# A two-layer graph attention kernel: joints written out, three masks, parts read in place, last sums in four banks, a new order at the turn

### What is the reference?

```python
h = jnp.maximum(_layernorm(x, axis=-1), 0.0)
x = x + _L0_gnn_ref(h, adj, W_proj, W_att, b_att)
h = jnp.maximum(_layernorm(x, axis=-1), 0.0)
x = x + _L1_gnn_ref(adj, h, W1, att_src1, att_dst1, b1, W2, att_src2, att_dst2, b2)

# first layer (a), 8 heads of 32: out = relu(softmax_j(mask(leaky_relu(s_i + d_j + b))) @ (h @ W_proj))
# second layer, two steps, leaky_relu, masked softmax over the sources, the diagonal is set:
#   h = elu(gat(h, W1, 4 heads of 128) + b1)      (b)
#   h =     gat(h, W2, 1 head of 256)  + b2       (c)
```

### What does the change do?

It does five things. (1) joints() no longer uses a loop: on every engine all joints are written out, with constants for the semaphore values. (2) There are three masks instead of two, picked by n % 3, and XN, XM, SUMS and T have buffers of their own beside REST and V0. (3) PARTS is gone: the high part is the upper 16 bits of each f32 in V0, read in place as bf16 with a step of two elements, the middle part likewise of REST; only the low part is written. high_parts and middle_parts on ACT are gone. (4) sums2 has a bank of its own for each of its four blocks, and the transposes of step b at the turn go to the two b_o banks instead of b_m and b_g; project1 and the sums take later uses of these banks. (5) The order is new around the turn: the mask is made and transposed ahead of sums2, mean_row stands within sums2, project1(1) ahead of all_lows, whose blocks stand one by one between other work; on DVE top_c and differences_c go ahead of outputs0(1), and statistics of the next graph go behind weights_b(0); on ACT mask_transposed goes ahead of normalize("b").

Places where only a count of a semaphore moves by one are left out of the diff.

```diff
         a_o = [bank("a_o0", 3, 7), bank("a_o1", 3, 7)]
         a_g = bank("a_g", 1 + H0, 1 + H0)
         b_banks = ctx.enter_context(nc.psum_tensor("b_banks", [P, 4 * 512], F32))
-        b_o = [Bank(b_banks[:, 512 * q:512 * q + 512], signal(f"b_o{q}_full", 3), signal(f"b_o{q}_free", 7))
+        b_o = [Bank(b_banks[:, 512 * q:512 * q + 512], signal(f"b_o{q}_full", 4), signal(f"b_o{q}_free", 8))
                for q in range(2)]
-        b_m = Bank(b_banks[:, 1024:1536], signal("b_m_full", 4 + H1), signal("b_m_free", 4 + H1))
-        b_g = Bank(b_banks[:, 1536:2048], signal("b_g_full", H1 + 3), signal("b_g_free", 2))
+        b_m = Bank(b_banks[:, 1024:1536], signal("b_m_full", 3 + H1), signal("b_m_free", 3 + H1))
+        b_g = Bank(b_banks[:, 1536:2048], signal("b_g_full", H1 + 2), signal("b_g_free", 1))
         b_c = [b_o[0], b_o[1], b_m, b_g]
         scores_c = b_banks[:].rearrange("p (b w) -> p b w", b=NB)[:, :, F2:F2 + 2]
 
...
         C0 = K0 + 1
         rest_store = sb("rest_store", [P, NB * H0 * 2 * C0])
         REST = rest_store[:].rearrange("p (b h u c) -> p b h u c", b=NB, h=H0, u=2)
-        XN = rest_store[:, 0:NB * D].rearrange("p (b d) -> p b d", b=NB)
-        XM = rest_store[:, NB * D:2 * NB * D].rearrange("p (b d) -> p b d", b=NB)
+        XN = sb("XN", [P, NB, D])
+        XM = sb("XM", [P, NB, D])
 
         v0_store = sb("v0_store", [P, NB * H0 * 2 * C0])
         V0 = v0_store[:].rearrange("p (b h u c) -> p b h u c", b=NB, h=H0, u=2)
-        SUMS = v0_store[:, 0:H0 * NB * C0].rearrange("p (h b c) -> p h b c", h=H0, b=NB)
-        T = v0_store[:, H0 * NB * C0:H0 * NB * (C0 + K0)].rearrange("p (h b c) -> p h b c", h=H0, b=NB)
+        SUMS = sb("SUMS", [P, H0, NB, C0])
+        T = sb("T", [P, H0, NB, K0])
+
+        def upper_halves(store):
+            return store[:].bitcast(BF16).rearrange("p (b h u c t) -> p b h u c t", b=NB, h=H0, u=2, t=2)[:, :, :, :, :, 1]
+
+        LOW = sb("LOW", [P, NB, H0, 2, C0], BF16)
+        HI, MID = upper_halves(v0_store), upper_halves(rest_store)
+        PARTS = (HI, MID, LOW[:])
         rows_w = {"a": sb("rows_w0", [P, KB, LO + H0]), "b": sb("rows_w1", [P, KB, LO + H1])}
         cols_w = sb("cols_w2", [P, FB, 2])
         rows_w_high = sb("rows_w1_high", [P, KB, LO + H1], F32R)
...
 
         X = [sb(f"X{p}", [P, NB, D]) for p in range(2)]
         ADJ = sb("ADJ", [P, NB, N], I32)
-        MASK = [sb(f"MASK{p}", [P, NB, N], BF16) for p in range(2)]
+        MASK = [sb(f"MASK{q}", [P, NB, N], BF16) for q in range(3)]
         MASKT = sb("MASKT", [P, NB, N], U8)
         X1 = [sb(f"X1{p}", [P, NB, D]) for p in range(2)]
         OUT = sb("OUT", [P, NB, F2])
...
         GS = {"a": sb("GS_a", [P, N], F32R), "b": sb("GS_b", [P, N], F32R)}
         RT = {"a": sb("RT_a", [P, N]), "b": sb("RT_b", [P, N])}
         SC = {t: sb("SC_" + t, [P, NB, (2 * LO if t == "a" else LO) + heads[t]]) for t in "ab"}
-        PARTS = sb("PARTS", [P, 3, NB, H0, 2, C0], BF16)
         SIGN = [sb(f"SIGN{q}", [P, NB, N], I8) for q in range(2)]
         HIGH = [sb(f"HIGH{q}", [P, NB, N], U8) for q in range(2)]
         NEGR = sb("NEGR", [P, NB, H0])
...
                 store(n)
             sp.wait_ge(s_out.sem, s_out.after(B - 1, 16))
 
-        def joints(engine, joint):
+        def joints(joint):
 
             joint(None, None, None, None, 0, 0)
             joint(None, None, 0, 0, 1, 1)
             joint(0, 0, 1, 1, 2, 0)
-            with engine.Fori(0, B // 2 - 2) as i:
+            for i in range(B // 2 - 2):
                 joint(2 * i + 1, 1, 2 * i + 2, 0, 2 * i + 3, 1)
                 joint(2 * i + 2, 0, 2 * i + 3, 1, 2 * i + 4, 0)
             joint(B - 3, 1, B - 2, 0, B - 1, 1)
...
 
             def rest(n):
 
-                pool.wait_ge(s_hi.sem, s_hi.after(n, 1))
-                pool.tensor_tensor(REST[:, 0:2], V0[:, 0:2], PARTS[:, 0, 0:2], ALU.subtract).then_inc(s_rest[0].sem, 1)
-
-            def low_part(n, half):
-                pool.wait_ge(s_mid.sem, s_mid.after(n, half + 1))
-                b = slice(2 * half, 2 * half + 2)
-                pool.tensor_tensor(PARTS[:, 2, b], REST[:, b], PARTS[:, 1, b], ALU.subtract).then_inc(s_lo.sem, 1)
+                pool.wait_ge(s_u.sem, s_u.after(n, 1))
+                pool.tensor_tensor(REST[:, 0:2], V0[:, 0:2], HI[:, 0:2], ALU.subtract).then_inc(s_rest[0].sem, 1)
+
+            def low_part(n):
+                pool.wait_ge(s_rest[0].sem, s_rest[0].after(n, 1))
+                pool.tensor_tensor(LOW[:, 0:2], REST[:, 0:2], MID[:, 0:2], ALU.subtract).then_inc(s_lo.sem, 1)
 
             def x_and_mean(n, p):
...
                                    bk.t[:].bitcast(BF16).rearrange("p (b i) -> p b i", b=2),
                                    ACT.Copy, scale=F8_ONE).then_inc(bk.free.sem, 1)
 
-            def high_parts(n, half):
-                act.wait_ge(s_u.sem, s_u.after(n, half + 1))
-                b = slice(2 * half, 2 * half + 2)
-                act.activation(PARTS[:, 0, b], V0[:, b], ACT.Copy).then_inc(s_hi.sem, 1)
-
-            def middle_parts(n, half):
-                act.wait_ge(s_rest[half].sem, s_rest[half].after(n, 1))
-                b = slice(2 * half, 2 * half + 2)
-                act.activation(PARTS[:, 1, b], REST[:, b], ACT.Copy).then_inc(s_mid.sem, 1)
-
             def all_lows(n, blocks):
                 if started(n) and blocks[0] == 0:
                     act.wait_ge(s_sums.sem, s_sums.after(n - 1, H0))
...
                         act.wait_ge(cst_b.sem, 2)
                     row_exps("b", nb, b_m, 2)
                 if A:
-                    mean_row(na)
+                    all_lows(na, (0, 1))
                     signs(na, 0)
-                    all_lows(na, (0, 1))
+                    all_lows(na, (2, 3))
                     signs(na, 1)
-                    all_lows(na, (2, 3))
-                if A:
                     signs(na, 2)
                     head_sums(na, 0)
                 for h in range(H1):
...
                     column_exps(nb)
                     for b in (3, 0, 1, 2):
                         values2(nb, b)
+                if NX:
+                    mask_transposed(nx)
                 if A:
                     normalize("b", na, X1[pa], range(NB))
                 if NX:
-                    high_parts(nx, 0)
-                if A:
-                    h_transposed("b", na, 0, b_m, 1)
-                    h_transposed("b", na, 1, b_g, 1)
-                if NX:
-                    mask_transposed(nx)
-                    high_parts(nx, 1)
-                    middle_parts(nx, 0)
-                    middle_parts(nx, 1)
-
-            joints(act, joint)
+                    mean_row(nx)
+                if A:
+                    h_transposed("b", na, 0, b_o[0], 1)
+                    h_transposed("b", na, 1, b_o[1], 1)
+
+            joints(joint)
 
         @block.vector
         def _(dve):
...
             def values0(n, half):
                 bk = a_o[half]
                 if half == 0:
+                    if started(n):
+                        dve.wait_ge(s_pv["a"].sem, s_pv["a"].after(n - 1, H0))
                     dve.tensor_copy(V0[:, :, :, 1, K0], SC["a"][:, :, 0:H0]).then_inc(s_den["a"].sem, 1)
                 dve.wait_ge(bk.full.sem, bk.full.after(n, 1))
                 for j in range(2):
...
 
             def rest(n):
 
-                dve.wait_ge(s_hi.sem, s_hi.after(n, 2))
-                if started(n):
-                    dve.wait_ge(s_lo.sem, s_lo.after(n - 1, 2))
-                dve.tensor_tensor(REST[:, 2:4], V0[:, 2:4], PARTS[:, 0, 2:4], ALU.subtract).then_inc(s_rest[1].sem, 1)
-
-            def low_part(n, half):
-                dve.wait_ge(s_mid.sem, s_mid.after(n, half + 1))
-                b = slice(2 * half, 2 * half + 2)
-                dve.tensor_tensor(PARTS[:, 2, b], REST[:, b], PARTS[:, 1, b], ALU.subtract).then_inc(s_lo.sem, 1)
+                dve.wait_ge(s_u.sem, s_u.after(n, 2))
+                dve.tensor_tensor(REST[:, 2:4], V0[:, 2:4], HI[:, 2:4], ALU.subtract).then_inc(s_rest[1].sem, 1)
+
+            def low_part(n):
+                dve.wait_ge(s_rest[1].sem, s_rest[1].after(n, 1))
+                dve.tensor_tensor(LOW[:, 2:4], REST[:, 2:4], MID[:, 2:4], ALU.subtract).then_inc(s_lo.sem, 1)
 
             def elu(n, h):
 
...
                     sums = bk.t[:, 0:2 * (F1 + 1)].rearrange("p (b c) -> p b c", c=F1 + 1)
                     inverse("b", n, 2 * h + half + 1, sums[:, :, F1], 2)
                     if h:
-                        dve.wait_ge(b_m.full.sem, b_m.full.after(n, 3 + h))
+                        dve.wait_ge(b_m.full.sem, b_m.full.after(n, 2 + h))
                     dve.tensor_tensor(Y[:, 2 * half:2 * half + 2, :], sums[:, :, 0:F1],
                                       rden["b"][:, 0:2].unsqueeze(2).to_broadcast([P, 2, F1]),
                                       ALU.mult).then_inc(bk.free.sem, 1)
...
                 if blocks[0] == 0:
```

(218 more changed lines are left out.)

21 lines of the change are left out of this document (10 added, 11 removed).

### What did one profiled run look like?

One profiled execution on the slowest core, in us unless ns is written; L12 is line 12 of the kernel. 1 busy time (PEld: TensorE's weight loads), 2 busy tenths in 40 slices (PEclk: granted clock), 3 DMA queues, 4 the chain that ended last, 5 costly groups with the idle time before them and its releaser, 6 DMA issues.

```text
span 1316.4 us, 32777 instructions
## 1 busy us (share of the span) xinstructions
PE 1151.4 (87%) x12272; PEld 979.9 (74%) x12464; DVE 999.5 (76%) x2298; ACT 814.2 (62%) x1474; POOL 547.8 (42%) x607
## 2 busy tenths in 40 slices
PE   4669899898989989898998989899898988989775
PEld 2548778696877869687786968778697877868665
DVE  5578687887878788787878878787887878778572
ACT  4746677565667757566775656677675657756221
POOL 1436345353534535353453536345353534535220
PEclk9869999999999999999999999999999999999897
DMA  5000010101101010110101011010101101000000
GB/s 171 18 33 18 2 49 18 49 18 34 34 2 49 18 50 18 33 34 2 50 18 49 18 34 34 3 48 18 50 18 33 34 9 42 2 17 2 6 12 16
DMA packets 27978, 38.23 MB, mean 29 GB/s; under 512 B 1456, under 2 KB 18992, under 8 KB 27824
## 3 DMA queue, kind: packets, MB, share of 16 engines
q1 hardware_dynamic: 27824, 36.05, 8.5%
HBM read 27.66 MB, written 8.39 MB: 27 GB/s over the span
## 4 chain that ended last, share of the span: by engine, by line
PE 29%; issue 21%; POOL 19%; DVE 17%; ACT 13%; POOLq 0%; DVEq 0%; DMA 0%; ACTq 0%
PE b_banks L1116 6%; ACT SIGN L480 5%; PE b_banks L1132 5%; PE a_o L1086 4%; POOL LOWS L359 4%; POOL v_store L364 3%; POOL GLOWS L361 3%; PE a_o L1100 3%; POOL rest_store L351 2%; PE b_banks L990 2%; PE b_banks L991 2%; POOL X L369 2%; PE b_banks L992 2%; DVE weights L781 2%; PE a_g L1063 1%
## 5 line engine op out<-in xcount | busy, mean ns | idle before, releaser
L480 ACT ACTIVATE SIGN<-a_g,NEGR 128x512 int8<-128x512 f32 x512 | 309.3, 692 | 31.5 <-PE a_g L1063 26.1
L1116 PEld LDWEIGHTS b_banks<-V,weights 128*128 128x128 f32 x2048 | 238.1, 192 | 3.8 <-issue 1.2
L1116 PE MATMUL b_banks<-V,weights 128*128 128x129 f32 x2048 | 239.0, 275 | 0.8 <-DVE V L752 0.8
L1100 PE MATMUL a_o<-PARTS,HIGH 128*128 128x66 bf16 x6144 | 210.3, 194 | 15.2 <-DVE HIGH L764 15.2
L1100 PEld LDWEIGHTS a_o<-PARTS,HIGH 128*128 128x128 fp8e4 x6144 | 198.6, 98 | 0.0
L781 DVE SCALAR_TENSOR_TENSOR weights<-b_banks,SC_b,MASK 128x512 f32<-128x512 f32 x256 | 174.2, 742 | 8.0 <-PE b_banks L1063 7.0
L1132 PE MATMUL b_banks<-V,weights 128*128 128x257 f32 x512 | 137.2, 422 | 37.3 <-DVE weights L781 37.3
L990 PE MATMUL b_banks<-W_high,GT_high 128*128 128x258 f32 (+1 forms) x384 | 133.2, 347 | 21.3 <-DVE GT_low L735 19.8
L1132 PEld LDWEIGHTS b_banks<-V,weights 128*128 128x128 f32 x512 | 104.5, 211 | 61.2 <-issue 32.1
L359 POOL TENSOR_TENSOR LOWS<-MS,SS 128x132 f32<-128x132 f32 x128 | 71.3, 557 | 139.2 <-ACT SS L489 139.2
L991 PE MATMUL b_banks<-W_low,GT_high 128*128 128x258 f32 (+1 forms) x384 | 126.8, 330 | 0.0
(11 more groups left out here) (164 smaller groups left out, 2263.9 us busy)
## 6 DMA issues: line engine op xcount, KB each, us to landing
ADJ<-in_adj_dram SPq DMA_DIRECT2D x16, 1024.0 KB, 5.1
X<-in_x_dram SPq DMA_DIRECT2D x16, 512.0 KB, 4.0
out_dram<-OUT SPq DMA_DIRECT2D x16, 512.0 KB, 2.9
V<-in_L_gnn_W_dram SPq DMA_DIRECT2D x2, 512.0 KB, 8.3
WP<-in_L_gnn_W_proj_dram SPq DMA_DIRECT2D x1, 256.0 KB
weights<-in_L_gnn_W_att_dram SPq DMA_DIRECT2D x1, 256.0 KB
weights<-in_L_gnn_att_dst_dram SPq DMA_DIRECT2D x1, 256.0 KB, 8.9
weights<-in_L_gnn_att_src_dram SPq DMA_DIRECT2D x1, 256.0 KB, 8.7
```

The source lines that it names most:

```text
L480: ins = act.activation(SIGN[h % 2][:, b, :], a_g.t[:], ACT.Sign, bias=NEGR[:, b, h:h + 1])
L1100: ins = pe.matmul(bk.t[:, at:at + 2 * C0], HIGH[h % 2][:, j, b * P:(b + 1) * P].bitcast(F8), PARTS[:, k, j, h], start=(j == 0 and k == 0), ...
L1116: ins = pe.matmul(bk.t[:, at:at + F1 + 1], W[(p + h) % 2][:, j, b * P:(b + 1) * P], V1[:, j, h, :], start=(j == 0), stop=(j == NB - 1))
```

### How fast was the old version?

| what | value |
|---|---|
| time, median of 3 | 1317.89 us (1317.24 to 1318.74) |
| the profiled execution: its own time, its span | 1318.25 us, 1316.4 us |
| busy: PE, PEld, DVE, ACT, POOL | 1151.4 (87%), 979.9 (74%), 999.5 (76%), 814.2 (62%), 547.8 (42%) us |
| chain that ended last: PE, issue, POOL, DVE, ACT | 29%, 21%, 19%, 17%, 13% |
| matmuls of a first-layer head with the parts (line 1100), 6144 | 210.3 us busy |
| one ACT copy of half a high or middle part (lines 456, 461) | 1.08 us |
| mean granted TensorE clock | 0.96 |

### Faster or slower?

New time over old: 1.0132, so slower.

The changed kernel is slower: 1334.22 us (median of 4, 1333.34 to 1337.3) against 1317.57 us (1316.71 to 1318.74), ratio 1.0132 (95% interval 1.012 to 1.0144). Its span is 1332.7 us, the mean granted clock 0.962.

A forecast was written before the change was run, and what follows sets the result against it. TensorE was taken to bound the turn, busy 69.54 of 76.40 us a joint. Gains of 4.35 us less 1.4 left 2.9 us in each of 16 joints, 46 us, so 1272 us, range 1242 to 1300.

The forecast's parts named there:

- the deduction for the new order behind the turn: DVE does statistics between the weights and the second pair of values, delaying the second head's weights: 1.4 us a joint lost.
- the clock down as a gain of 0.85 us: First last sums, 5.40 us in one turn, 3.72 in the other: with less TensorE idling ahead, its clock may not drop.
- The loop's edge: Issue of 2.1 us ahead of the second layer's score rows, one turn in two, goes with joints written out: 0.9 us a joint.
- The last weights: Last sums wait 2.3 to 2.4 us for them; taking the scores' top ahead of the normalized sums wins 1.8 us a joint.
- The low parts: The wait for them, 6.3 us in some eight joints, shrinks as two ACT copies leave their chain: 0.8 us a joint.
- The strongest way to the other side: First layer's head products: reading parts with a two-element step might double their 140 us, giving about 1410 us; slower overall 0.07.
- the four gains: Per joint: last weights 1.8 us, loop's edge 0.9, low parts 0.8, clock at the first last sums 0.85; together 4.35 us.

### Why was the prediction wrong?

The prediction said 1272 us, faster by 46; the kernel took 1334.22, slower by 16.65.

**The step that failed** is the deduction for the new order behind the turn: it allowed 1.4 us a joint, for DVE's statistics alone. The stage from all_lows (the mask's products with the parts) to the first sums1 (the second layer's first head) lost 3.3 us (13.71 to 17.03). This is the main cause of the slowdown: with the order of that region put back on TensorE, ACT and DVE, and all else of the change kept, the kernel took 1282.58 us, 51.6 less. The other way round, the same order put into the kernel before with its joints written out took it from 1324.11 to 1350.04 us. Of the 3.3 us, 1.7 are more waiting, 0.9 the lower clock (17.03 on average, 16.12 where the clock stays full) and 0.5 a spread that used to stand in the turn.

- Half is not on DVE. The spread of head 0 stands behind two blocks of all_lows, its signs behind ACT's copies of these blocks, and the spread of head 1 behind both last projections. Spread, signs, masked weights and sums0 are a chain through TensorE, ACT, DVE and TensorE. The first spread, of 0.5 us, comes late and with ACT's copies puts the first signs 3.95 us behind all_lows instead of 1.1; the second lets ACT wait 2.63 us. Putting back spreads and signs, and the small DVE step that feeds them, gave 27.5 us. I had read this order from the diff as a reordering of equal work and gave it no price.
- The other 24.1 us came with DVE: the second head's weights stood behind statistics and the second pair of values, as the prediction had seen. Its 1.4 us a joint, 22 us in 16, was about right for this half.
- TensorE's clock is a part of both halves. In the kernel after, nine of the twelve steady joints show it at the lower of its two levels (1.2 of 2.4 GHz) for part of this stage or the next: a joint with the dip takes some 78.05 us, one without 76.50. So the dips cost about 1.2 us a joint, an estimate from these two. The dip falls behind a turn with 1.13 and 1.88 us of idle and a further wait of 0.98 us for the signs. With the region put back no steady joint of the profiled execution shows it. The prediction had the clock down as a gain of 0.85 us. At the last sums the gain came: they take 3.75 us in every turn, where before they took 5.40 us in some and 3.72 in the others. But eight of twelve steady joints before had a dip in the turn, and nine have one now behind it.

**The loop's edge** was priced at 0.9 us a joint. It was not worth that: with the joints written out and nothing else changed, the kernel took 1324.11 us against 1316.96. The 2.1 us of issue went, but they had stood in place of the wait for the low parts: joints with the issue hardly waited for these, the others waited 1.5 us, and written out every joint waits 1.4 us (6.3 to 11.2 us in eight joints). Besides, the wait for the signs grew (2.7 to 10.4 us), because a 0.16 us DVE instruction ahead of the signs now met POOL's 2.35 us addition into OUT in 9 joints instead of 2 and was held until that ended. That it met it is, I take it, a matter of phase and not of unrolling; no run moves the phase alone. In the kernel after this instruction stands elsewhere and isn't held (0.18 us in all 16 joints).

**The last weights**, for which the last sums waited 2.3 us, were priced at 1.8 us. About right: with top_c ahead of the normalized sums, and the mask's transposes in the wait, the wait is 1.1 us, the last stage won 0.7 us and 0.9 us of transposes left the turn.

**The low parts**, whose chain lost two ACT copies, were priced at 0.8 us, and TensorE's wait for them fell by 0.16 us (6.3 to 5.0 us in eight joints). The copies are gone, but DVE ran late: its second pair of scaled values takes 2.42 us where the first takes 0.78, beside POOL, which now makes REST and LOW just then. The timeline of the kernel after:

```profile
716.44 1.95 POOL L349 TENSOR_TENSOR LOW<-rest_store 128x1056 bf16<-128x1056 f32 x1
716.60 2.42 DVE L701 TENSOR_TENSOR v_store<-v_store,SC_a 128x264 f32<-128x264 f32 x2
...
719.32 0.48 DVE L817 SCALAR_TENSOR_TENSOR OUT<-b_banks,rden_b,OUT 128x256 f32<-128x256 f32 x1
719.72 1.28 DVE L727 TENSOR_TENSOR GT_low<-b_banks,GT_high 128x512 fp32r<-128x512 f32 x2
721.10 0.40 PE L969 MATMUL b_banks<-GT_high,rows_w_high 128*36 128x512 f32 x1 [1.88 <-DVE GT_low L727]
```

The low half of H and with it the score rows queue behind this pair; the turn's 1.88 us of idle follow. With the region put back and this pair taken out of their way as well, the kernel took 1274.71 us, 7.9 less than with the region alone. The score rows then wait 0.70 us instead of 1.88, but the wait for the low parts, 0.6 us until then, grows to 1.4: they still came late without the copies. The Trainium skill says in "SBUF — State Buffer", section "Who interferes with whom", that a DVE instruction with two SBUF inputs contends with a GpSimd instruction that reads SBUF, as does a tensor_scalar in a two-port mode, and that the one that comes second is blocked for the whole of the other. By that rule the scaled values (two SBUF inputs) wait until POOL's has ended, and so does the small instruction ahead of the signs (a tensor_scalar), if it runs in such a mode; the traces agree (2.42 against 0.78 us; 2.35 against 0.16 us, ending with POOL's).

**The strongest way to the other side**, that reading in place halves the rate of the products, did not come. The step of two costs little: 126.8 instead of 118.4 ns a matmul of 264 columns and 31.6 instead of 30.9 one of 66, 0.7 us a joint or 11 us in all, if each is on the path. It is a real cost that the sum lacked.

With the region put back, the rest of the change gains 34.4 us over the kernel before. The forecast to hold against this is not 46 us but the four gains without the deduction, 4.35 us a joint or some 70 us. So the gains were sized at twice their worth too, by the loop's edge and the low parts above all, and the step of two was left out: this is the other half of the miss. By the profiles, TensorE's idle time a joint went from 6.91 us before to 7.82 after, and to 5.86 with the region put back; the rest of that gain is the clock, which then shows no dip.

What stays open: why the clock falls in this stage in nine of twelve steady joints and not in the other three, whose waits are the same. No run separates that.

### What carries over to other kernels?

When a diff reorders work without changing it, follow each chain that crosses engines link by link, from the first short instruction that feeds it, and ask when that one is issued now; two spreads of 0.5 us issued late, with their signs, cost 27.5 us here, where the removed copies took 0.16 us a joint off the wait they were meant to shorten. A change of order can hand its gain to the next wait in line, and it moves the phase of everything behind it: short DVE instructions with someone waiting belong away from long POOL instructions. And an "issue" gap is a gain only if nothing else is ready to hold that instruction or one soon behind it: look whether the joints without the gap wait elsewhere, as they did here.

### What did the runs show of the hardware?

- A DVE instruction of 0.16 us took 2.35 us beside a POOL instruction and ended with it, to within 0.04 us.
- TensorE reading bf16 with a step of two elements: 7% slower at 264 columns, 2% at 66. ACT writing 1056 bf16 elements a partition with that step: 1.39 us instead of 1.08.
- The same stage took 16.12 us with 1.83 us of idle at the full clock, and 17.65 us with the same idle where the granted clock was 0.90.
